# Linear attention with routed experts: every expert result scattered by accumulation, a third zT buffer, and a block closed without GpSimd's drain

**Profiler page.** How to read it: one execution, slowest core, us unless ns; L and a number is a source line. 1 busy time by engine, 2 the same in 40 slices (tenths; PEclk the granted TensorE clock), 3 DMA queues, 4 the chain that set the end, 5 groups by cost and what they waited for, 6 DMA issues and landing times.

```text
span 179.2 us, 4632 instructions
## 1 busy us (share of the span) xinstructions
PE 144.2 (80%) x1106; PEld 133.3 (74%) x1106; DVE 114.8 (64%) x414; ACT 105.4 (59%) x332; POOL 102.2 (57%) x111
## 2 busy tenths in 40 slices
PE   0076797999975986977699879999999899999810
PEld 0065797999854965856699779999999888989710
DVE  3899576999863775959546555666666656545410
ACT  8487896996453554554363756656675555656500
POOL 7500000899574465464245544887887888887840
PEclk9999999999998799999999999999999999999985
DMA  4996000760077733343116864988888777643510
GB/s 162 335 340 283 0 0 0 258 229 5 0 204 220 225 109 104 89 104 102 42 54 180 273 199 126 164 178 167 163 163 177 138 181 162 112 41 35 43 45 0
DMA packets 18873, 24.24 MB, mean 135 GB/s; under 512 B 2624, under 2 KB 12992, under 8 KB 18720
## 3 DMA queue, kind: packets, MB, share of 16 engines
q1 hardware_dynamic: 13456, 19.50, 34.1%
q0 software_dynamic: 5392, 4.46, 18.5%
HBM read 17.59 MB, written 6.36 MB: 134 GB/s over the span
## 4 chain that ended last, share of the span: by engine, by line
PE 65%; DVE 14%; issue 5%; ACT 4%; another core or an unknown queue 3%; DMA 2%; DVEq 1%; POOLq 1%; POOL 1%; ACTq 0%
PE bank L632 21%; PE bank L644 20%; PE bank L586 5%; PE bank L538 3%; PE bank L529 3%; PE bank L577 3%; DVE feat_q L907 3%; PE bank L602 2%; PE bank L592 2%; DVE heads L920 2%; PE bank L617 2%; DMA x<-in_x 2%; PE bank L624 2%; DVE rden L917 2%
## 5 line engine op out<-in xcount | busy, mean ns | idle before, releaser
L493 ACT ACTIVATE hT<-bank,b 128x128 f32<-128x128 f32 x156 | 44.6, 370 | 34.2 <-PE bank L632 33.7
L365 POOL DMA_INDIRECT out<-rows,token_at x29 | 45.5, 1568 | 13.5 <-DVE rows L948 9.5
L350 POOL DMA_INDIRECT rows<-z_rows,token_at x32 | 30.5, 952 | 28.1 <-PE bank L632 12.8
L644 PE MATMUL bank<-w,hT 128*128 x312 | 43.3, 282 | 3.7 <-issue 2.1
L632 PE MATMUL bank<-zT,feat_k 128*128 128x128 f32 x312 | 42.4, 279 | 2.9 <-DVE x L927 1.5
L644 PEld LDWEIGHTS bank<-w,hT 128*128 128x128 f32 x312 | 37.8, 191 | 5.5 <-issue 5.0
L632 PEld LDWEIGHTS bank<-zT,feat_k 128*128 128x128 f32 x312 | 37.8, 191 | 4.9 <-DVE zT L933 3.9
L381 POOL TENSOR_TENSOR feat_k<-feat_k,k_exp 128x256 f32<-128x256 f32 x16 | 14.4, 918 | 26.3 <-ACT k_exp L472 25.7
L933 DVE TENSOR_SCALAR zT<-xn,ln_g,ln_b 128x128 f32 x39 | 13.7, 351 | 9.0 <-issue 7.4
L948 DVE SCALAR_TENSOR_TENSOR rows<-y_own,weight,rows 128x128 f32 x39 | 13.7, 351 | 7.3 <-DVE y_own L940 4.2
L602 PE MATMUL bank<-kv_all,feat_q 128*128 128x144 f32 x64 | 11.9, 311 | 6.4 <-DVE feat_q L907 6.4
(11 more groups left out here) (114 smaller groups left out, 237.6 us busy)
## 6 DMA issues: line engine op xcount, KB each, us to landing
feat_k<-in_w1T SPq DMA_DIRECT2D x39, 256.0 KB
z_rows<-xn SPq DMA_DIRECT2D x4, 528.0 KB, 6.1
w<-in_w2T SPq DMA_DIRECT2D x1, 2048.0 KB, 9.3
out<-x SPq DMA_DIRECT2D x8, 256.0 KB
x<-in_x SPq DMA_DIRECT2D x2, 768.0 KB, 7.2
x<-in_x SPq DMA_DIRECT2D x2, 256.0 KB, 3.0
b<-in_b SPq DMA_DIRECT2D x1, 512.0 KB, 4.9
rows<-z_rows,token_at POOLq DMA_INDIRECT x32
```

Source lines behind the costliest of these rows:

```text
L350: g.indirect_dma_start(out=rows[:, t, :], out_offset=None, in_=z_dram, in_offset=bass.IndirectOffsetOnAxis(ap=token_at[:, t:t + 1], axis=0 ...
L365: g.indirect_dma_start(out=out_rows, out_offset=bass.IndirectOffsetOnAxis(ap=token_at[:, t:t + 1], axis=0), in_=rows[:, t, 0:D], in_offset ...
L493: last = a.activation(hT[:, par, c * P:(c + 1) * P], bank[hidden_bank(s)][:, c * P:(c + 1) * P], ACT.Relu, bias=b1[:, c, bass.ds(e, 1)])
L644: last = t_.matmul(bank[y_bank(s)][:, 0:D], hT[:, par, c * P:(c + 1) * P], w2[:, bass.ds(e * (FC * D) + c * D, D)], start=(c == 0), stop=( ...
```

**Old kernel.**

- median of 3 runs: 180.24 us (178.51 to 181.07)
- profiled execution: 181.02 us, span 179.2 us
- tensor engine busy: 144.2 us (80%), mean granted clock 0.973
- vector engine busy: 114.8 us (64%)
- ScalarE busy: 105.4 us (59%)
- GpSimd busy: 102.2 us (57%)

**Computes.**

```
# x: 16 x 256 x 128, f32; 4096 tokens; 16 heads of 8; 8 experts, F = 512
xn = layernorm(x)

# attention, per sequence of 256 tokens
q, k = elu(xn @ Wq.T) + 1, elu(xn @ Wk.T) + 1
v    = xn @ Wv.T
kv, k_sum = einsum('bnhd,bnhm->bhdm', k, v), k.sum(axis=1)
att = (q @ kv) / (q . k_sum + 1e-6) @ Wo.T

# experts: each token goes to one
aff = xn @ centroids.T
e = argmax(aff); alpha = sigmoid(aff[e])
h = relu((layernorm(xn) * ln_g[e] + ln_b[e]) @ w1[e].T + b1[e])
ffn = alpha * (xn + h @ w2[e].T + b2[e]) + (1 - alpha) * xn

out = x + att + ffn
```

**Patch.**

- The last three tiles are scattered with accumulation like the others; the gathers of x plus attention, their buffers and the additions are gone.
- zT has three buffers instead of two and is made two steps ahead instead of one; for the first two steps it is made ahead of the attention work of its turn.
- The numerator product of a turn stands before the hidden layer in the tensor engine's order. The second step's hidden layer waits for 12 attention sums instead of 14; three output banks are assigned anew, with one wait on the heads for it.
- The block is closed without GpSimd's drain.

```diff
@@ -49,11 +49,10 @@
     PER_WORD = 3
     TURN = 3
     LOOK = 3
+    ZT_RING = 3
     FFN_AT = NB
     G_TWO = (2, 5, 8, 11, 14)
     S_TWO = (3, 6)
-    LATE = 3
-    LATE_AT = 14
     PIECES = 8
     TP = NT // PIECES
     TO_TILES = 1.5 * P * 2.0 ** 23
@@ -150,10 +149,9 @@
         heads = sb("heads", [P, 2, TB, D])
         headsT = sb("headsT", [P, 2, TB * P])
 
-        base_late = sb("base_late", [P, LATE, D])
         scaled = sb("scaled", [P, TURN, D])
         rowsT = xn
-        zT = sb("zT", [P, 2, P])
+        zT = sb("zT", [P, ZT_RING, P])
         hT = sb("hT", [P, 2, F])
         weight = sb("weight", [P, 2, 1])
         y_own = sb("y_own", [P, 2, D])
@@ -164,8 +162,6 @@
         w1_in = [sem(f"w1_in{i}") for i in range(W1_RING)]
         z_out = sem("z_out")
         gather_in = [sem(f"gather_in{i}") for i in range(AHEAD)]
-        base_in = [sem(f"base_in{i}") for i in range(LATE)]
-        late_ready = sem("late_ready")
         base_out = sem("base_out")
         y_out = sem("y_out")
 
@@ -193,7 +189,7 @@
         turn_done, rowsT_ready, zt_ready, h_done, h_ready, y_done, y_own_ready, weight_ready, y_ready = (
             sem(n) for n in ("turn_done", "rowsT_ready", "zt_ready", "h_done", "h_ready", "y_done", "y_own_ready", "weight_ready", "y_ready"))
 
-        block = ctx.enter_context(nc.Block())
+        block = ctx.enter_context(nc.Block(no_gpsimd_drain=True))
 
         def chunk_of(t):
 
@@ -222,7 +218,7 @@
 
         def out_bank(b):
 
-            return bank[{NB - 2: 1, NB - 1: 4}.get(b, 2 if b % 2 else 6)]
+            return bank[{NB - 3: 1, NB - 2: 4, NB - 1: 1}.get(b, 2 if b % 2 else 6)]
 
         def w1_place(s):
 
@@ -352,27 +348,12 @@
                     in_offset=bass.IndirectOffsetOnAxis(ap=token_at[:, t:t + 1], axis=0),
                 ).then_inc(gather_in[t % AHEAD], 16)
 
-            def gather_base(i):
-
-                g.indirect_dma_start(
-                    out=base_late[:, i, :], out_offset=None, in_=out_rows,
-                    in_offset=bass.IndirectOffsetOnAxis(ap=token_at[:, NT - LATE + i:NT - LATE + i + 1], axis=0),
-                ).then_inc(base_in[i], 16)
-
             def scatter_added(t):
 
                 pool.wait_ge(y_ready, min(t + E, NSTEP))
                 g.indirect_dma_start(
                     out=out_rows, out_offset=bass.IndirectOffsetOnAxis(ap=token_at[:, t:t + 1], axis=0),
                     in_=rows[:, t, 0:D], in_offset=None, compute_op=ALU.add,
-                ).then_inc(y_out, 16)
-
-            def scatter_whole(t):
-
-                pool.wait_ge(y_ready, min(t + E, NSTEP))
-                g.indirect_dma_start(
-                    out=out_rows, out_offset=bass.IndirectOffsetOnAxis(ap=token_at[:, t:t + 1], axis=0),
-                    in_=rows[:, t, 0:D], in_offset=None,
                 ).then_inc(y_out, 16)
 
             for b in range(NB):
@@ -397,12 +378,8 @@
                     pool.wait_ge(turn_done, s + LOOK + 2)
                     gather(next(gathers))
             pool.wait_ge(base_out, 16 * PIECES)
-            for t in range(NT - LATE):
+            for t in range(NT):
                 scatter_added(t)
-                if 0 <= t - LATE_AT < LATE:
-                    gather_base(t - LATE_AT)
-            for t in range(NT - LATE, NT):
-                scatter_whole(t)
 
         @block.scalar
         def _(act):
@@ -613,6 +590,8 @@
             def out_project(b, par):
                 pe.wait_ge(ht_copied, b + 1)
                 wait_for(pe, base_ready, b - 1)
+                if b == NB - 2:
+                    pe.wait_ge(heads_ready, NB)
                 for j in range(TB):
                     mm = t_.matmul(out_bank(b)[:, j * D:(j + 1) * D], headsT[:, par, j * P:(j + 1) * P], wo[:, :],
                                    start=True, stop=True)
@@ -627,9 +606,9 @@
                 pe.wait_ge(zt_ready, s + 1)
                 pe.wait_ge(w1_in[s % W1_RING], 16 * (s // W1_RING + 1))
                 if s == 1:
-                    pe.wait_ge(base_ready, NB - 2)
+                    pe.wait_ge(base_ready, NB - 4)
                 for c in range(FC):
-                    last = t_.matmul(bank[hidden_bank(s)][:, c * P:(c + 1) * P], w1_now[:, s % W1_RING * FC + c, :], zT[:, par, :],
+                    last = t_.matmul(bank[hidden_bank(s)][:, c * P:(c + 1) * P], w1_now[:, s % W1_RING * FC + c, :], zT[:, s % ZT_RING, :],
                                      start=True, stop=True)
                 last.then_inc(h_done, 1)
 
@@ -669,10 +648,10 @@
                     project_q(j)
                 if 0 <= s + LOOK < NT:
                     turn_rows(s + LOOK)
+                if j - 1 < NB:
+                    num(j - 1, (j - 1) % 2)
                 if 0 <= s < NSTEP:
                     hidden(s, s % 2)
-                if j - 1 < NB:
-                    num(j - 1, (j - 1) % 2)
                 if 0 <= j - 2 < NB:
                     turn_heads(j - 2, j % 2)
                 if s >= 1:
@@ -926,11 +905,11 @@
                 two = x[:, b * TB:(b + 1) * TB, :]
                 v_.tensor_tensor(two, out_bank(b)[:, 0:TB * D].rearrange("p (j d) -> p j d", j=TB), two, ALU.add).then_inc(base_ready, 1)
 
-            def turned(s, par, e, tile):
+            def turned(s, e, tile):
 
                 dve.wait_ge(rowsT_ready, min(s + 1, NT))
-                wait_for(dve, h_done, s - 1)
-                v_.tensor_scalar(zT[:, par, :], one(rowsT, tile), ln_g[:, bass.ds(e, 1)], ln_b[:, bass.ds(e, 1)],
+                wait_for(dve, h_done, s - ZT_RING + 1)
+                v_.tensor_scalar(zT[:, s % ZT_RING, :], one(rowsT, tile), ln_g[:, bass.ds(e, 1)], ln_b[:, bass.ds(e, 1)],
                                  ALU.mult, ALU.add).then_inc(zt_ready, 1)
 
             def result(s, par, e, tile):
@@ -943,8 +922,6 @@
                 dve.wait_ge(weight_ready, s + 1)
                 dve.wait_ge(y_own_ready, s + 1)
                 wait_for(dve, y_ready, s)
-                if s >= NT - LATE:
-                    dve.wait_ge(late_ready, LATE)
                 v_.scalar_tensor_tensor(one(rows, tile), y_own[:, par, :], weight[:, par, :], one(rows, tile), ALU.mult, ALU.add)\
                   .then_inc(y_ready, 1)
 
@@ -958,12 +935,6 @@
                     divide(j - 1, (j - 1) % 2, q)
                 else:
                     q()
-
-            def add_base(i):
-
-                t = NT - LATE + i
-                dve.wait_ge(base_in[i], 16)
-                v_.tensor_tensor(rows[:, t, 0:D], rows[:, t, 0:D], base_late[:, i, :], ALU.add).then_inc(late_ready, 1)
 
             dve.wait_ge(small_in, 16 * 2)
             dve.wait_ge(bias_in, 16 * 2)
@@ -974,20 +945,19 @@
                 s = j - FFN_AT
                 if s >= 2:
                     result(s - 2, s % 2, steps.expert(s - 2), steps.tile(s - 2))
+                if -2 <= s < 0:
+                    turned(s + 2, steps.expert(s + 2), steps.tile(s + 2))
                 attention(j)
                 if s >= 2:
                     accumulate(s - 2, s % 2, steps.tile(s - 2))
-                if 0 <= s + 1 < NSTEP:
-                    turned(s + 1, (s + 1) % 2, steps.expert(s + 1), steps.tile(s + 1))
+                if 2 <= s + 2 < NSTEP:
+                    turned(s + 2, steps.expert(s + 2), steps.tile(s + 2))
                 if 0 <= s + LOOK + 2 < NT:
                     scale(s + LOOK + 2)
                 if 0 <= j - 3 < NB:
                     add_attention(j - 3)
-                if s == NT - LATE:
-                    for i in range(LATE):
-                        add_base(i)
-                if 0 <= s + 2 < NSTEP:
-                    steps.word(s + 2)
+                if 0 <= s + 3 < NSTEP:
+                    steps.word(s + 3)
 
 
 def kernel(L0_attn_x, L0_attn_Wq, L0_attn_Wk, L0_attn_Wv, L0_attn_Wo, L0_ffn_centroids, L0_ffn_ln_g, L0_ffn_ln_b,
```

**Estimate beforehand.** The tensor engine was taken to set the pace in the expert steps, leaving its idle time and the tail to win: 180.2 - 2.2 - 0.3 + 0.9 - 2.0 = 176.6 us, stated as 176.5, between 173.5 and 179.3 us 8 times in 10.

**Outcome.** Faster: a run takes 5.6% less time than it did.

The kernel takes 169.89 us (168.88 to 171.04, 10 runs) against 180.21 us (178.51 to 181.81, 10 runs) before: ratio 0.9436, 95% interval 0.9394 to 0.9478, some 10 us faster. The forecast was 176.5 us. Measured again later, beside the one before, it took 169.84 against 178.9 us, ratio 0.9499 (0.9407 to 0.9592). The kernel before has slower, disturbed runs (in the first set of experiments it spread from 178.0 to 185.4 us), which the ratios and its medians from here on leave out: 180.0 us in the first set, 178.9 in the second. The profiled execution took 169.59 us, its span 167.9 us.

What follows compares the result with a forecast made beforehand.

Steps and rivals of the forecast that it cites:

- the steps: Expert steps: the third zT buffer removes 0.2 us bubbles and the three additions of gathered rows go, 0.3 us saved.
- the drain: At the block's close: GpSimd's drain put at 2 us of the 4.9 us ending the span, though no row times it.
- The change-over: Between attention and experts: earlier zT, fewer awaited attention sums and the numerator product first win back 2.2 us of idle time.
- the 2.6 us of waits: Tensor engine idle before the first two hidden layers: 1.12 us for zT, 1.50 us for an attention sum; most expected back.
- 29.06 busy us out of 30: Expert steps, 100 to 130 us: tensor engine sets the pace, so gains lie only where it idles and in the tail.
- 4.9 us between the last bytes and the end: Tail: bytes move until about 174.3 us, span ends at 179.2; part scatter completion, the rest closing, 2 us of it drain.
- The accumulating last scatter: Tail: accumulating takes 1.55 us on GpSimd instead of 0.96 and must read its destination: +0.6 and an estimated +0.3 us.
- GpSimd, with 32 scatters of 1.86 us: Rival, no separate chance: GpSimd becomes pacemaker behind the tensor engine, the drain costs nothing, the last scatter is dearer: 181.2 us.

**Why the prediction was wrong.**

The forecast was 3.6 us faster, to 176.5 us; the kernel got about 10 us faster, to 169.89 us. The direction was right and every term too small in size: the steps (0.3 us forecast, 2.9 measured) and the drain (2.0 forecast, 4.0 measured) above all.

**The main cause.** No single part makes the gain; three stretches share it about evenly. The change-over from attention to experts gave 3.0 us (9.74 to 6.76 us from the last feat_q to the first added row), the last 18 expert steps 2.9 us (37.37 to 34.46 us, against 38.3 us in two other kernels with the old order), and the tail 2.5 us (7.36 to 4.85 us). Together 8.4 us, of 9.1 us between the medians (178.9 and 169.84 us) on the chip where both were measured a second time. What remains, under 1 us there and nearly 2 us in the first comparison, lies in stretches that the change hardly touches and that vary by chance.

**The change-over, forecast 2.2 us, measured 3.0.** The reading was right: the hidden layers of the first two steps waited 1.12 and 1.50 us, and these waits went. It was too small because only part of the 2.6 us of waits was counted, and because they are not all that the new order takes out: the second hidden layer starts 2.7 us after the last feat_q instead of 5.6, and with the numerator product first, the last heads start 2.3 us after it instead of 4.1. The earlier zT and the order alone gave 2.2 us (7.56 us); the wait for 12 attention sums instead of 14 gave 0.6 us by itself, because zT then held the step, and 0.8 us on top of the order. Of two conditions that end close together, taking one away shows the other.

**The steps, forecast 0.3 us, measured 2.9.** This is the largest miss. The prediction took 29.06 busy us out of 30 as proof that the steps had nearly nothing to give. That was read at 100 to 130 us, and there the change gained nothing: steps 0 to 20 took 41.7 to 42.0 us in each of ten traces. It wasn't proof for the steps after them, which no row of the prediction covers. In the last 18 steps two things were to be had:

- The third zT buffer and zT two steps ahead: 1.4 us (35.87 to 34.46 us, both without gathers; the rest of the new order acts only up to the second step). Little of it was listed as idle time: ahead of the weight loads that read zT there are 0.8 us in this stretch before, and 0.6 in the kernel without gathers. It stands as busy time instead, as shown below.
- The three late gathers: 1.7 us with the new order (36.14 us with them, 34.46 without). The prediction had counted only the vector engine's additions and GpSimd's time. The cost came through ScalarE, which in all six traces with these gathers idled 1.9 us and came back 3.0 to 3.1 us after the first one began, so that the tensor engine waited 2.3 us for hT in these steps instead of 0.7. What delays ScalarE is open; the link with the gather is shown by putting the gathers back and taking them out, not the mechanism.

The last 18 steps of four kernels by busy time (length, PE, PEld, DVE, ACT, POOL, clock, DMA share, GB/s), first of the kernel before:

```profile
134.50:171.90 37.40, 34.37 (x281) 32.33 (x279) 21.20 (x79) 20.51 (x74) 30.36 (x22) 1.00 0.61 108
```

without gathers, old order:

```profile
133.30:169.20 35.90, 34.12 (x281) 32.45 (x279) 20.43 (x75) 20.47 (x74) 28.01 (x19) 1.00 0.61 107
```

with gathers, new order:

```profile
129.20:165.30 36.10, 32.93 (x279) 31.60 (x277) 20.79 (x77) 20.54 (x74) 29.54 (x22) 1.00 0.61 110
```

and of the kernel after:

```profile
128.60:163.00 34.40, 32.75 (x279) 31.57 (x277) 19.74 (x74) 20.48 (x74) 27.48 (x19) 1.00 0.65 111
```

The new order takes 1.4 us from PE's busy time for the same matmuls. Most of it is the hidden layer's (length, PE, PEld, clock, DMA share, GB/s of its instructions alone), without gathers in the old order and in the kernel after:

```profile
133.30:169.20 35.90, 17.96 (x131) 15.61 (x129) 1.00 0.61 107
128.60:163.00 34.40, 16.93 (x129) 15.57 (x128) 1.00 0.65 111
```

In the timeline of this stretch 3 to 7 of its groups of eight matmuls last 1.16 us in each kernel with the old order; in those with the new all last 1.06 us. Every group of 1.16 us starts 0.05 to 0.07 us after its zT is done, so it had to wait, and all the other groups of the old order start 0.13 us or more after it. One in the kernel before, whose zT is done at 165.18 us:

```profile
164.83 0.35 DVE L933 TENSOR_SCALAR zT<-xn,ln_g,ln_b 128x128 f32 x1 [0.23 <-issue]
165.23 1.16 PE L632 MATMUL bank<-zT,feat_k 128*128 128x128 f32 x8
```

So a short wait for zT costs more than the list of idle times shows, and part of it is counted as busy time. The gathers take theirs from the idle time: 3.2 us with them in the third row, 1.65 in the last. A busy share above 90% hid both.

In steps 0 to 20 the new order takes PE's busy time down as well, from 40.16 to 39.74 us, but the time stays, since the two waits for hT behind the paired gathers of sorted rows grow by as much. The rows call them issue, but each ends 0.33 us after hT is done, as those put down to hT do. Without late gathers in the old order, and the kernel after:

```profile
PE bank L620 <- issue: 1.7, 2, 0.9
PE bank L623 <- issue: 2.1, 2, 1.1
```

These 2.1 us are left in the kernel after. What else paces these steps isn't shown.

**The drain, forecast 2.0 us, measured 4.0 by itself.** With the drain alone taken away, the tail from the last addition to the end fell from 7.36 to 3.39 us. The prediction split 4.9 us between the last bytes and the end by guess, though the closing line of the trace has the numbers: GpSimd's drain ran from 172.28 us for 6.74 us, while SyncE had seen every scatter land at 174.75 us. The Trainium skill (VectorE: DVE Perf Modes, "The DRAIN you can't avoid") tells of boilerplate drains at a program's start and end of about 12 ns on all five engines. The closing drains of this kernel's block aren't of that size but for SyncE's 7 ns: the vector engine's took 366 ns, the tensor engine's 805, ScalarE's 814 and GpSimd's 6,735, so that figure can't be carried over to them.

**The accumulating last scatter, forecast +0.9 us, measured +1.0 to +1.5.** Without the drain the tail is 3.39 and 3.77 us with a plain last scatter and 4.77 and 4.85 us with an accumulating one. It takes GpSimd 0.6 us longer to issue, it lands 3.3 us after its start instead of 2.2, and GpSimd is a little behind. With the drain in place the same replacement cost only 0.35 us, since the drain covered the landing: it ended 6.85 us after the start of an accumulating last scatter and 6.50 us after that of a plain one. So the two parts don't add: after all of the change the drain is worth 2.9 us (172.78 us with it, 169.84 without), and the tail gained 2.5 us where the prediction had 1.1. The Trainium skill (DMA: Bandwidth & Descriptors, "Rules for kernel authors") states that an accumulating DMA reads its destination and writes it later; the later landing agrees with that.

**What could have turned it.** The prediction feared that GpSimd, with 32 scatters of 1.86 us, would set the pace. In the kernel after it holds up the end only over the last six scatters, which run back to back, and starts the last one 0.63 us after its row.

**The chance part.** The attention turns took 32.9 to 36.9 us in ten traces, with no order by kernel: four of the traces (two of kernels with the new order, two without) have a stretch of 3.4 us at 1.2 GHz there and took 35.1 to 36.9 us, the other six, at 2.4 GHz, 32.9 to 34.5. The kernel before, in that stretch:

```profile
56.00:60.00 4.00, 3.14 (x13) 2.95 (x13) 3.14 (x10) 1.46 (x4) 0.94 (x1) 0.63 0.76 218
```

Just ahead of it the tensor engine had idled 1.92 us:

```profile
56.86 0.97 PE L602 MATMUL bank<-kv_all,feat_q 128*128 128x144 f32 x3 [1.92 <-DVE feat_q L907]
```

The idle time doesn't decide it: the same kernel with only the drain removed idled 2.00 us at the same place, the kernel after with the gathers back 1.92 us, and both kept the full clock there. In the kernel before without the late gathers a low clock of 6.8 us fell into the change-over, which then took 11.86 us instead of 9.74; in the six traces with the earlier zT it never did. Whether the closed gap makes such a dip rarer, and so brings part of the last microsecond, isn't settled by so few traces.

**What to carry to other kernels.**

Look at the closing instructions of a kernel that uses GpSimd's DMAs: if another engine already waits for every transfer, the drain is bare time, here 4 us, and it hides costs that appear once it is gone. Read a stretch's possible gain from each of its halves, not from one 30 us window at 97%, and compare the lengths of like groups: the hidden layer's groups that were 0.1 us longer than the others were those that had waited for zT. Here the gain lay in the last 18 steps. Look what other engines do when GpSimd issues a gather with another DMA right behind it. And where a step waits for two conditions that end within a microsecond, only moving both pays.

**What the runs showed of the hardware that was not expected.**

- GpSimd's drain at the close lasted 6.7 to 7.4 us in all six traces that had it. It ended 5.3 to 5.5 us after GpSimd was done with the last scatter, and 3.5 to 4.3 us after that scatter had been seen to land. SyncE's took 7 ns.
- An indirect scatter of 128 rows of 512 bytes took GpSimd 1.55 us with accumulation and 0.96 without, and landed 3.3 us after its start instead of 2.2.
- ScalarE idled 1.9 us at the first of three indirect gathers in all six kernels that had them, though it takes no part in them, and as long at each of two pairs of gathers issued back to back in all ten. It came back 3.0 to 3.2 us after the gather began. The cause is open.
- A scatter landed at 173.6 us and the span ended at 174.2: without the drain the close itself is 0.5 us.
